# One projection-plus-Gelu tile in PSUM instead of two tiles and two VectorE passes

### Which function is being tuned?

```python
xp = x + resize(pos_embed, 96x96)
attn = softmax((xp q_w' + q_b) (prototypes k_w' + k_b)' / 16)   # 16 prototypes per pixel
out = attn (prototypes v_w' + v_b) out_w' + out_b               # the plain projection
bn = batch_norm(depthwise_conv3x3(out))
y = out + gelu(bn) + x
return group_norm(y, 8 groups) * gn_g + gn_b
```

### Which lines change?

Gelu is written back over its own input in `conv_ps`, which now has three units in turn. The two matmuls of the plain projection come one unit later than before, after that Gelu, and accumulate onto its result. VectorE then makes one pass, `conv_ps` plus x, with the sum for the group norm. `out_ps` and G are gone. Since both parts now have one scale, the scales are set up otherwise: one power of two for the plain weight, found with a matmul by ones, and the batch norm folded into the convolution weights, so that Gelu needs no bias. The squares of a block's last two units stand ahead of the next block's first Gelu in every block, and VectorE's softmax steps stand before the unit's add.

```diff
+SLOTS = 3
-        conv_ps = ctx.enter_context(nc.psum_tensor("conv_ps", [P, 2, 2, 512], F32))
-        out_ps = ctx.enter_context(nc.psum_tensor("out_ps", [P, 2, 512], F32))
+        conv_ps = ctx.enter_context(nc.psum_tensor("conv_ps", [P, SLOTS, 2, 512], F32))
...
+            def add_plain(k, n, at):
+                h, s = divmod(n, STRIPS)
+                until(pe, gelu_done, at + 1)
+                for row_half in range(2):
+                    y0 = row_half * HROWS
+                    last = nc.tensor.matmul(conv_ps[:, n % SLOTS, row_half, :], Wt[:, h * PASSES + PLAIN, :],
+                                            T[:, k % 2, y0:y0 + HROWS, 2 + s * COLS:2 + s * COLS + COLS],
+                                            start=False, stop=True, skip_group_check=True)
+                last.then_inc(out_done, 1)
...
-                            until(pe, gelu_done, at - 1)
-                            conv_half(i, k, n, 0)
...
+                            until(pe, y_done, at - 2)
+                            conv_half(i, k, 0, 0)
...
+                            if not first:
+                                add_plain((k - 1) % RING, TILES - 1, at - 1)
+                            until(pe, y_done, at - 1)
                             conv_half(i, k, 1, 0)
...
                         conv_half(i, k, n, 1).then_inc(conv_done, 1)
-                        until(pe, out_added, at)
...
-                        for row_half in range(2):
-                            last = nc.tensor.matmul(
-                                out_ps[:, row_half, :], Wt[:, h * PASSES + PLAIN, :],
...
+                        if n > 0:
+                            add_plain(k, n - 1, at - 1)
...
-                        until(act, y_done, at - 1)
-                        nc.scalar.activation(G[:, n % 2, :], conv_ps[:, n % 2, :, :].rearrange("p a b -> p (a b)"),
-                                             ACT.Gelu, bias=gb[:, h:h + 1], scale=gs[:, h:h + 1])\
-                            .then_inc(gelu_done, 1)
+                        whole = conv_ps[:, n % SLOTS, :, :].rearrange("p a b -> p (a b)")
+                        nc.scalar.activation(whole, whole, ACT.Gelu, scale=gs[:, h:h + 1]).then_inc(gelu_done, 1)
...
-            SQUARES = [{3: (0,), 4: (1,), 5: (2,)},
-                       {0: (-3,), 1: (-2,), 2: (-1, 0), 4: (1,), 5: (2,)},
-                       {0: (-3,), 1: (-2, -1), 3: (0,), 4: (1, 2), 5: (3,)}]
+            SQUARES = {0: (-2, -1), 2: (0,), 3: (1,), 4: (2,), 5: (3,)}
...
-            def add_out(k, n, at):
+            def add_x(k, n, at):
                 h, s = divmod(n, STRIPS)
                 dve.wait_ge(out_done, at + 1)
                 v = halves(k)[:, h, :, s * COLS:(s + 1) * COLS]
-                nc.vector.scalar_tensor_tensor(out=v, in0=out_ps[:, :, :].rearrange("p a (y x) -> p (a y) x", x=COLS),
-                                               scalar=osc[:, h:h + 1], in1=v, op0=ALU.mult, op1=ALU.add)\
-                    .then_inc(out_added, 1)
-
-            def add_gelu(k, n, at):
...
-                nc.vector.scalar_tensor_tensor(out=v, in0=G[:, n % 2, :].rearrange("p (y x) -> p y x", x=COLS), scalar=1.0,
-                                               in1=v, op0=ALU.mult, op1=ALU.add, accum_out=ystat[:, 0, h, c:c + 1])\
-                    .then_inc(y_done, 1)
+                nc.vector.scalar_tensor_tensor(out=v, in0=conv_ps[:, n % SLOTS, :, :].rearrange("p a (y x) -> p (a y) x", x=COLS),
+                                               scalar=1.0, in1=v, op0=ALU.mult, op1=ALU.add,
+                                               accum_out=ystat[:, 0, h, c:c + 1]).then_inc(y_done, 1)
```

More of the change, by code:

```diff
@@ L67 @@
 T2G = len(GROUPS)
-PROB_SCALE = 1024.0
-WT_SCALE = 256.0
-UNSCALE = 1.0 / (PROB_SCALE * WT_SCALE)
+SLOTS = 3
+LO_SCALE = 2048.0
+WT_SCALE = 8192.0
+PLAIN_TOP = 16384.0
 LOW, PLAIN = 3, 4
@@ L94, in build @@
         E = sb("E", [W, ROWS, NP])
-        G = sb("G", [P, 2, ROWS * COLS])
         junk = sb("junk", [P, ROWS * COLS], BF16)
@@ L115, in build @@
         gb = sb("gb", [P, HALVES])
-        osc = sb("osc", [P, HALVES])
+        span = sb("span", [P, 3])
         bnw = sb("bnw", [P, 3, HALVES])
@@ L132, in build @@
         qwS, kwS, vwS, owS = wS
-        Wf = G[:, 0, 0:HALVES * PASSES * P // 2].bitcast(F16).rearrange(
+        Wf = spare[:, 4864:4864 + HALVES * PASSES * P // 2].bitcast(F16).rearrange(
             "p (h q s n) -> p h q s n", h=HALVES, q=PASSES, n=NP)
-        CW = G[:, 1, 0:HALVES * 10 * NP].rearrange("p (h t n) -> p h t n", h=HALVES, n=NP)
-        Whi = G[:, 1, 320:480].bitcast(F16).rearrange("p (h t n) -> p h t n", h=HALVES, n=NP)
-        Wlo = G[:, 1, 480:640].bitcast(F16).rearrange("p (h t n) -> p h t n", h=HALVES, n=NP)
-        conv_ps = ctx.enter_context(nc.psum_tensor("conv_ps", [P, 2, 2, 512], F32))
-        out_ps = ctx.enter_context(nc.psum_tensor("out_ps", [P, 2, 512], F32))
+        CW = spare[:, 5504:5824].rearrange("p (h t n) -> p h t n", h=HALVES, n=NP)
+        ones = spare[:, 5824:5824 + P]
+        Whi, Wlo, Wsm = [spare[:, at:at + 160].bitcast(F16).rearrange("p (h t n) -> p h t n", h=HALVES, n=NP)
+                         for at in (1600, 1760, 2592)]
+        conv_ps = ctx.enter_context(nc.psum_tensor("conv_ps", [P, SLOTS, 2, 512], F32))
         lg_ps = ctx.enter_context(nc.psum_tensor("lg_ps", [P, 512], F32))
@@ L144, in build @@
         tr16 = tr_ps[:, :].bitcast(F16)
-        means_ps = out_ps[:, 0, 0:2 * HALVES]
-        pos_ps = [conv_ps[:, 1, 0, :], conv_ps[:, 1, 1, :], out_ps[:, 0, :]]
+        means_ps = conv_ps[:, 2, 0, 0:2 * HALVES]
+        pos_ps = [conv_ps[:, 1, 0, :], conv_ps[:, 1, 1, :], conv_ps[:, 2, 0, :]]
         small_in, weights_in, pos_in = sem("small_in"), sem("weights_in"), sem("pos_in")
@@ L155, in build @@
         gelu_done = sem("gelu_done")
-        out_added, y_done = sem("out_added"), sem("y_done")
+        y_done = sem("y_done")
         lg_done, lg_copied = sem("lg_done"), sem("lg_copied")
@@ L164, in build @@
         norm_done = sem("norm_done")
-        PE_KV, PE_A, PE_WT = 1, 2, 4
-        PE_POS = (3, 5, 6)
-        VEC_KV, VEC_A, VEC_WF, VEC_L0, VEC_WT, VEC_L1, VEC_L2 = range(1, 8)
+        PE_KV, PE_A, PE_SUM, PE_WT = 1, 2, 3, 5
+        PE_POS = (4, 6, 7)
+        VEC_KV, VEC_A, VEC_MAG, VEC_WF, VEC_L0, VEC_WT, VEC_L1, VEC_L2 = range(1, 9)
         def until(eng, semaphore, value):
@@ L279, in _ @@
             nc.gpsimd.memset(Wf, 0.0)
+            nc.gpsimd.memset(ones, 1.0)
             nc.gpsimd.memset(neghalf[:, :], -0.5).then_inc(pool_setup, 1)
@@ L367, in resized_rows @@
                                SCALED[scale], ch, n == 0, n == len(terms) - 1)
-            pe.wait_ge(vec_setup, VEC_A)
+            pe.wait_ge(vec_setup, VEC_MAG)
+            for h in range(HALVES):
+                last = nc.tensor.matmul(second[:, 68:69], ones, mag[:, 1, h:h + 1], start=h == 0, stop=h == HALVES - 1)
+            last.then_inc(pe_setup, 1)
             pe.wait_ge(pos_in, 16)
@@ L435, in conv_half @@
                 y0 = row_half * HROWS
+                dst = conv_ps[:, n % SLOTS, row_half, :]
                 for dx in range(3):
-                    nc.tensor.matmul(conv_ps[:, n % 2, row_half, :], Wt[:, h * PASSES + dx, :],
+                    nc.tensor.matmul(dst, Wt[:, h * PASSES + dx, :],
                                      T[:, k % 2, 1 + y0:1 + y0 + HROWS, 1 + s * COLS + dx:1 + s * COLS + dx + COLS],
@@ L442, in conv_half @@
                 shifted = Tlow[:, k % 2, :].rearrange("p (y x) -> p y x", x=TW)
-                return nc.tensor.matmul(conv_ps[:, n % 2, row_half, :], Wt[:, h * PASSES + LOW, :],
+                return nc.tensor.matmul(dst, Wt[:, h * PASSES + LOW, :],
                                         shifted[:, y0:y0 + HROWS, 1 + s * COLS:1 + s * COLS + COLS],
                                         start=False, stop=True)
+            def add_plain(k, n, at):
[7 more added lines that the diff above has]
+                last.then_inc(out_done, 1)
             for m in range(2):
@@ L461, in body @@
                     t, kb, m, mk = RING * i + k, k % BLOCKS, RING * i + k + 2, (k + 2) % RING
-                    image_ended = kb == 0 and not (isinstance(t, int) and t == 0)
+                    first = isinstance(t, int) and t == 0
+                    image_ended = kb == 0 and not first
                     for n in range(TILES):
-                        h, s = divmod(n, STRIPS)
                         at = TILES * t + n
@@ L467, in body @@
                             until(pe, t2_copied, T2G * t + 2)
-                        if n != 1:
-                            until(pe, gelu_done, at - 1)
-                            conv_half(i, k, n, 0)
-                        if n == 0:
+                            until(pe, y_done, at - 2)
+                            conv_half(i, k, 0, 0)
                             if fronted(m) and not late(k):
@@ L474, in body @@
```

(109 more changed lines are left out.)

### What did one profiled run look like?

How to read it: one execution, slowest core, us unless ns; L and a number is a source line. 1 busy time by engine, 2 the same in 40 slices (tenths; PEclk the granted TensorE clock), 3 DMA queues, 4 the chain that set the end, 5 groups by cost and what they waited for, 6 DMA issues and landing times.

```text
span 1331.2 us, 21705 instructions
## 1 busy us (share of the span) xinstructions
PE 1062.4 (80%) x7038; PEld 449.3 (34%) x7038; DVE 1053.3 (79%) x1541; ACT 951.1 (71%) x1295; POOL 494.0 (37%) x322
## 2 busy tenths in 40 slices
PE   5688798887879887787877879888787987888770
PEld 5433343333333333332333333333333433333320
DVE  2488888878978886878868888887888788888880
ACT  0188687786868776687766868778686877868680
POOL 2000714508071440905308072440807145080716
PEclk9899899898989988999989999989998998989995
DMA  9460693939669393774929659393965929396436
GB/s 350 155 252 15 219 373 109 391 107 349 243 231 360 106 382 114 290 302 145 392 70 346 247 213 378 106 382 117 350 240 209 382 96 381 129 349 243 183 121 284
DMA packets 66804, 323.22 MB, mean 243 GB/s; under 512 B 11424, under 2 KB 12704, under 8 KB 66464
## 3 DMA queue, kind: packets, MB, share of 16 engines
q1 hardware_dynamic: 57504, 307.42, 59.8%
q10 hardware_dynamic: 9216, 14.76, 5.2%
HBM read 156.40 MB, written 150.99 MB: 231 GB/s over the span
## 4 chain that ended last, share of the span: by engine, by line
issue 63%; POOL 32%; POOLq 4%
POOL ring L314 32%; POOLq L302 4%; POOL Tlow L281 0%; POOLq L80 0%; POOL G L279 0%; POOL bnw L292 0%; POOLq L318 0%; POOL ring L277 0%; POOL bnw L289 0%; POOL bnw L294 0%; POOL T L285 0%; POOL Z L282 0%; POOL T L286 0%; POOL A L278 0%; POOL Z L283 0%
## 5 line engine op out<-in xcount | busy, mean ns | idle before, releaser
L437 PE MATMUL conv_ps<-T,Wt 128*128 128x512 f16 x1728 | 527.7, 415 | 72.8 <-ACT G L590 68.1
L774 DVE SCALAR_TENSOR_TENSOR ring<-out_ps,osc,ring 128x1024 f32<-128x1024 f32 x288 | 368.2, 1278 | 116.6 <-PE out_ps L491 115.9
L314 POOL TENSOR_SCALAR ring<-ring,aff 128x1536 f32<-128x1536 f32 x192 | 439.7, 2305 | 2.8 <-issue 2.8
L590 ACT ACTIVATE G<-conv_ps,gb,gs 128x1024 f32<-128x1024 f32 x288 | 344.8, 1197 | 102.4 <-DVE ring L785 53.5
L785 DVE SCALAR_TENSOR_TENSOR ring<-G,ring 128x1024 f32<-128x1024 f32 x288 | 382.9, 1341 | 0.0
L552 ACT ACTIVATE junk<-ring 128x1024 bf16<-128x1024 f32 x288 | 302.6, 1051 | 92.7 <-issue 78.9
L304 POOL TENSOR_TENSOR aff<-gst 128x2 f32<-128x2 f32 x16 | 3.1, 194 | 812.5 <-DVE gst L799 812.5
L491 PE MATMUL out_ps<-T,Wt 128*128 128x512 f16 x576 | 188.5, 410 | 99.8 <-DVE ring L774 91.5
L437 PEld LDWEIGHTS conv_ps<-T,Wt 128*128 128x128 f16 x1728 | 153.8, 100 | 279.5 <-ACT G L590 96.8
L443 PE MATMUL conv_ps<-Tlow,Wt 128*128 128x512 f16 x576 | 239.1, 415 | 0.0
L532 ACT ACTIVATE T<-tr_ps 128x768 f16<-128x768 f16 (+3 forms) x240 | 165.0, 687 | 86.2 <-PE tr_ps L423 79.2
(11 more groups left out here) (86 smaller groups left out, 532.4 us busy)
## 6 DMA issues: line engine op xcount, KB each, us to landing
ring<-in_x SPq DMA_DIRECT2D x192, 768.0 KB, 7.7
out<-ring SPq DMA_DIRECT2D x192, 768.0 KB, 5.5
Tlow<-T ACTq DMA_DIRECT2D x288, 50.0 KB, 4.5
ring<-in_pos SPq DMA_DIRECT2D x1, 4096.0 KB, 15.1
ring<-in_kwT SPq DMA_DIRECT2D x1, 256.0 KB, 2.9
ring<-in_vwT SPq DMA_DIRECT2D x1, 256.0 KB, 3.1
ring<-in_qw SPq DMA_DIRECT2D x1, 256.0 KB, 3.8
ring<-in_owT SPq DMA_DIRECT2D x1, 256.0 KB, 4.3
```

Source lines behind the costliest of these rows:

```text
L314: nc.gpsimd.tensor_scalar(at_u, at_u, aff[:, 2, h:h + 1], aff[:, 4, h:h + 1], ALU.mult, ALU.add).then_inc(norm_done, 1)
L437: nc.tensor.matmul(conv_ps[:, n % 2, row_half, :], Wt[:, h * PASSES + dx, :], T[:, k % 2, 1 + y0:1 + y0 + HROWS, 1 + s * COLS + dx:1 + s * ...
L590: nc.scalar.activation(G[:, n % 2, :], conv_ps[:, n % 2, :, :].rearrange("p a b -> p (a b)"), ACT.Gelu, bias=gb[:, h:h + 1], scale=gs[:, h ...
L774: nc.vector.scalar_tensor_tensor(out=v, in0=out_ps[:, :, :].rearrange("p a (y x) -> p (a y) x", x=COLS), scalar=osc[:, h:h + 1], in1=v, op ...
```

### How long did it take before?

| | us |
|---|---|
| median of 3 timed runs (lowest, highest) | 1339.9 (1334.93, 1343.68) |
| span of the profiled execution | 1331.2 |
| TensorE matmuls busy | 1062.4 (80%) |
| VectorE busy | 1053.3 (79%) |
| ScalarE busy | 951.1 (71%) |
| GpSimd busy | 494.0 (37%) |

### What was expected?

No engine was taken as full; hand-overs, mostly on VectorE, bound the loop. Gain 137 - 38 = about 100 us, 1340 - 100 = 1240, put at 1235 us for the clock, range 1170 to 1290.

### Did it help?

New time over old: 1.0357, so slower.

The changed kernel takes 1384.16 us (median of 3 runs, 1382.72 to 1386.42): 1.0357 times the kernel before, with a 95% interval of 1.0295 to 1.0419. It is slower by about 3.6%. The ratios given here are those on record; they need not be the quotient of two medians printed (1384.16 / 1339.9 is 1.033).

What follows compares the result with a forecast made beforehand.

Steps and rivals of the forecast that it cites:

- 137 us of waits on VectorE removed: Loop over units: 91.5 us of TensorE waiting for VectorE's first pass, plus 45 us more put down to VectorE.
- 38 us added: New costs: 35 us for TensorE stalls behind ScalarE and held banks, 3 us for the longer weight setup.
- a clock that should drop less often: TensorE's clock should drop less often, making the time a little less than 1240 us: 1235.
- the charge of 35 us for a late ScalarE stalling TensorE in order: At each projection matmul, waiting for its unit's Gelu stalls TensorE; banks held until the last add: 35 us.
- The way to the other side: Convolution-to-add chain serialises TensorE and ScalarE per unit: 288 x 0.5 = 144 us, about 1350 us; slower by over 1%: 0.04.

### Why was the prediction wrong?

The prediction was 1235 us, a gain of 100, from 137 us of waits on VectorE removed against 38 us added, and 5 us more for a clock that should drop less often. The change lost 3.6%. A block, below, is six units, with one exponent of the softmax on ScalarE; a bank is one of the three places for a unit in `conv_ps`, free again when VectorE has added its unit.

- **The main cause: the projection now stands behind Gelu, and TensorE and VectorE, which work in program order, stand behind the projection.** Before, the projection had a tile of its own and waited for no Gelu. Now a late Gelu holds the projection, and with it the next convolutions, transposes and logits, and VectorE's add. TensorE's new waits for Gelu (140.2 us) and for a bank (14.6 us) used up what went (91.5 us for VectorE and 68.1 us of the convolution for Gelu, 159.6 in all); its waits for logits and transposes grew by 44.5 us, about the loss of 44 us (1384.16 - 1339.9). With the projection moved ahead of Gelu, and the same number of matmuls, Gelus and adds, the kernel took 1259.52 us, 0.9496 times the kernel before, where the change takes 1.0357 times: the new order as a whole is worth 8.3%. The Trainium skill says in "PSUM — Partial Sum Buffer" (Engine vs sequencer instructions) that the queues of ScalarE and VectorE are strictly first in, first out and that matmuls start and complete in program order; the traces here agree, with TensorE standing 2.65 us ahead of one projection.

- **Where the gain stayed away and where the loss came from.** TensorE's idle time, as a mean over the blocks of the loop, shows two places. Behind ScalarE's exponent it was 3.01 us a block before and is 3.28 now: the waits for VectorE went, and waits for Gelu took their place. Between the Gelus of units 1 and 2, at the block's start, it went from 0.17 to 1.12 us, and 0.95 x 48 blocks = 46 us; the rest of the block changed by +0.27 and -0.34 us, so that the loop idles 42 us more. TensorE was also busy 12.2 us longer; the two profiled executions lie 51.2 us apart. At the block's start TensorE waits not for Gelu itself but for the logits' addition and for the copy of the transposes: squares, Gelu, projection and add stand in a row ahead of them. With the projection ahead of Gelu this second place falls to 0.00 us, and behind the exponent 3.05 us remain.

- **The step that failed is the charge of 35 us for a late ScalarE stalling TensorE in order.** The mechanism was named, exponent and squares both, and the size was out by a factor of four: the projection's waits for Gelu alone came to 140.2 us. The waits for logits and transposes, which the sum left out, grew by another 29.3 and 15.2 us (38.8 - 9.5 and 29.9 - 14.7), since VectorE and ScalarE work in order too and their next step stood behind the late unit. The 5 us for a clock that drops less often did not come either: the granted clock was 0.925, for 0.935 before.

- **Why the wait behind the exponent is so long: TensorE may run ahead by one unit, and ScalarE's absence is longer.** In one such block ScalarE is away from Gelu for 5.43 us around the exponent, of which two table loads are 2 x 1.28 us, and TensorE runs out of work 2.65 us before the projection may start. With Square in place of Exp, and so without the table loads, the changed kernel fell to 0.9891 times before, by 4.5%. The same edit in the kernel before brought 0.5% (0.9954): the convolution's wait for Gelu fell there too, by 37.5 us, but the projection's wait for VectorE grew by 25.5 us. The Trainium skill gives "~1283 ns" for a load in "ScalarE: Activation LUTs" (What ACT_TABLE_LOAD costs), and the profile has the same mean of 1283 ns. The Trainium skill adds there a drain of about 1380 ns for every switch to a different set; the trace shows none, with 1.31 us from the exponent's end at 619.28 us to ScalarE's next activation at 620.59 us and the load between them.

- **The new order of squares is a smaller part.** One square stands in that absence and two stand ahead of a block's first Gelu. With the old order put back alone the kernel took 1357.13 us, 1.0231 times before: 1.2% by the ratios, with intervals that just touch.

- **The credit of 137 us for waits on VectorE was right in size but not to be had.** The waits of 91.5 us for VectorE's first pass and of 68.1 us of the convolution for Gelu did vanish, and 14.6 us for a bank came. VectorE fell to 701.0 us busy, as forecast. But with the wait for Gelu taken away, 133.0 us of waits for VectorE's add came to light with VectorE only 56% busy: it stands for the exponent before its softmax steps, and the add is behind them. So even there the time was 1259.52 us and not 1235. Putting that add first as well did not help: 146.3 us of such waits and 1288.49 us, since the adds of later units then stand behind the softmax steps. A wait that ends on an engine need not be for that engine's load.

- **VectorE's steps ahead of its add are not the cause**: with the add put first again in the changed kernel it took 1383.34 us, 1.0418 times before (1.0363 to 1.0473), no better than the change.

- **The way to the other side, new waits of 144 us against 137, was the right one, and was given too small a chance.** It spread 0.5 us over all 288 units. The waits for Gelu came to about that sum, but bunched, 2.99 us a block and all of it behind the exponent, and its 1350 us was still too low, for it too left out the waits for logits and transposes.

What stays open: moving the projection changed its place in TensorE's order and the waits of ScalarE and VectorE together, and TensorE was also less busy, 1032.2 us for 1074.6, at a granted clock of 0.941 for 0.925. Of the 132.1 us between the two profiled executions (1382.4 and 1250.3 us), 89.7 are idle time of TensorE, most of it at the block's start, and 42.4 are busy time; why that fell was not separated. A projection two units late instead of one, which would give TensorE more to do ahead of it, was not tried.

### What carries over to other kernels?

Before a matmul is made to accumulate onto what another engine has written, find the longest absence of that engine from this work, and compare it with what TensorE can do ahead of that matmul in program order. Then follow what stands behind the matmul on every engine: here VectorE's addition of the logits was held up by an add that waited for the projection. Sum the new waits block by block at the places where the other engine does something else, rather than as an average over units. An engine's total of busy time tells little here: the change cut VectorE's by a third and lost time.

### What did the runs show of the hardware that was not expected?

- VectorE's pass with both operands in SBUF had a median of 1215 ns and a maximum of 2520, and all 49 above 1300 ns overlap with GpSimd's normalising. The pass that reads PSUM and SBUF has a median of 1225 and a maximum of 1227. GpSimd's normalising fell from a mean of 2305 ns (maximum 5900) to 1707 (maximum 2062), with nothing of it changed. The Trainium skill says in "SBUF — State Buffer" (Who interferes with whom) that a VectorE instruction with two SBUF inputs contends with a GpSimd instruction that reads SBUF; the traces agree.
- Gelu became faster, 1197 to 1078 ns, with its result in PSUM and without its bias operand. Which of the two gave the 119 ns was not tried.
